# Two attentions at the end of a decoder: order of score passes, a causal maximum in another bank, and more identity products

**Profile.** How to read it: one execution, slowest core, us unless ns; L and a number is a source line. 1 busy time by engine, 2 the same in 40 slices (tenths; PEclk the granted TensorE clock), 3 DMA queues, 4 the chain that set the end, 5 groups by cost and what they waited for, 6 DMA issues and landing times. The chain is left out here.

```text
span 453.6 us, 10038 instructions; the slowest of 8 cores (447.9 to 453.6 us)
## 1 busy us (share of the span) xinstructions
PE 388.9 (86%) x3514; PEld 238.0 (52%) x3514; DVE 345.3 (76%) x1010; ACT 237.6 (52%) x481; POOL 209.3 (46%) x299
## 2 busy tenths in 40 slices
PE   2773585679999889999999889999998988998884
PEld 1441353243545435444445578888886753654443
DVE  5555775889898999898885359999999867756453
ACT  2256763639877786667667624444444404532341
POOL 4358755877247523031302149999999620401001
PEclk9955788799999999999999999999999999999998
DMA  5595635843361312230300054111111102101000
GB/s 145 157 212 102 204 89 138 165 98 111 92 155 52 96 29 59 60 83 9 94 3 25 1 155 112 48 48 54 62 52 46 37 12 71 36 1 35 1 1 12
DMA packets 46480, 33.59 MB, mean 74 GB/s; under 512 B 6840, under 2 KB 42570, under 8 KB 46304
## 3 DMA queue, kind: packets, MB, share of 16 engines
q1 hardware_dynamic: 44544, 32.15, 27.8%
q10 hardware_dynamic: 1888, 0.82, 0.7%
HBM read 21.08 MB, written 0.26 MB: 47 GB/s over the span
## 5 line engine op out<-in xcount | busy, mean ns | idle before, releaser
L1288 DVE CUSTOM_DVE_ANT_0 m_masked<-tail_banks,m_maskq 128x256 bf16<-128x256 f32 x192 | 68.7, 420 | 5.7 <-PE tail_banks L1439 5.1
L1161 ACT ACTIVATE m_E<-tail_banks 128x1024 f32<-128x1024 f32 x64 | 62.1, 1021 | 15.9 <-PE tail_banks L1473 15.7
L587 PE MATMUL tail_banks<-held_c_phi,xT 128*128 128x128 f32 x512 | 62.6, 275 | 0.4 <-PEq L882 0.4
L587 PEld LDWEIGHTS tail_banks<-held_c_phi,xT 128*128 128x128 f32 x512 | 61.1, 192 | 3.1 <-issue 0.6
L365 ACT ACTIVATE c_E<-tail_banks 128x1024 f32<-128x1024 f32 x32 | 32.8, 1024 | 48.8 <-PE tail_banks L473 46.8
L1105 ACT ACTIVATE m_W<-m_W,m_bs 128x128 f32<-128x128 f32 (+1 forms) x128 | 46.3, 445 | 11.0 <-POOL m_W L1019 7.4
L1019 POOL TENSOR_TENSOR m_W<-m_W,m_future 128x256 f32<-128x256 f32 x56 | 39.3, 738 | 16.4 <-DMA m_W<-gates_g_dram 16.4
L327 POOL TENSOR_TENSOR c_half_sum<-c_E 128x512 f32<-128x512 f32 x32 | 40.6, 1270 | 5.5 <-ACT c_E L365 3.1
L404 DVE TENSOR_REDUCE c_M<-tail_banks 128x128 bf16<-128x1024 f32 x32 | 37.4, 1169 | 2.6 <-PE tail_banks L587 2.6
L1473 PE MATMUL tail_banks<-m_maskk,held_identb 128*128 128x512 bf16 x128 | 38.8, 384 | 0.0
L1486 PE MATMUL tail_banks<-m_E,m_bV 128*32 128x256 f32 x512 | 33.2, 384 | 0.4 <-DVE m_mx L1288 0.3
(11 more groups left out here) (314 smaller groups left out, 797.9 us busy)
## 6 DMA issues: line engine op xcount, KB each, us to landing
m_W<-gates_g_dram SPq DMA_DIRECT2D x28, 256.0 KB, 5.4
c_We<-in_c_W SPq DMA_DIRECT2D x16, 256.0 KB, 2.8
m_bq<-m_bparts SPq DMA_DIRECT2D x48, 64.0 KB
m_bk<-m_bparts SPq DMA_DIRECT2D x48, 64.0 KB
m_aq<-m_aparts SPq DMA_DIRECT2D x48, 32.0 KB, 2.8
m_ak<-m_aparts SPq DMA_DIRECT2D x48, 32.0 KB, 2.4
xT<-in_xT SPq DMA_DIRECT2D x4, 256.0 KB, 7.5
x_all<-in_x SPq DMA_DIRECT2D x1, 1024.0 KB, 9.3
```

The source lines that it names most:

```text
L587: return pe.matmul(self.L[u % 3][:, b * P:(b + 1) * P], xT[:, b, tt * P:(tt + 1) * P], phi[:, c * P:(c + 1) * P], start=b % 4 == 0, stop=T ...
L1161: act.activation(E[:, (2 * g + kt) % 4, :, :], Sc[:, i, :].rearrange("p (j q) -> p j q", j=GJ), ACT.Exp, scale=SCALE).then_inc(pair_free[i ...
L1288: ins = dve.tensor_tensor_reduce(masked[:, at, c, :], src[:, c * S:(c + 1) * S], maskq[:, qt], 1.0, -3e38, ALU.add, ALU.max, mx[:, qt, col ...
```

**Starting point.**

- time, median of 3 runs: 455.82 us (455.79 to 457.79)
- profiled execution: its own time: 455.63 us
- its span on the slowest core (core 6): 453.6 us
- spans of the eight cores: 451.3, 450.4, 448.1, 449.3, 451.7, 447.9, 453.6, 450.3 us
- TensorE matmuls busy, of the span: 388.9 us, 86%
- VectorE / ScalarE / GpSimd busy: 76% / 52% / 46%
- d on core 6, from its first transpose to its norm: 371.1 to 412.9 us
- e on core 6, from its first transpose to its norm: 412.9 to 443.4 us

**Task.**

```python
# d: self attention, values 64 wide per head
cp = leaky_relu(x @ Wc.T + bc)
q, k, v = split(cp)                                # 128, 128, 1024 columns
attn = softmax(q @ k.T / sqrt(8))                  # per head, 256 x 256
x = layernorm(x + (x + leaky_relu(attn @ v @ Wo.T + bo)))
# e: causal cross attention on the context, values 8 wide per head
Q, K, V = x @ Wq.T + bq, ctx @ Wk.T + bk, ctx @ Wv.T + bv
scores = where(causal, Q @ K.T / sqrt(8), -inf)
x = layernorm(x + softmax(scores) @ V @ Wo.T + bo)
```

**Modification.**

- `AWAKE_NORM`, the identity products at the end of the mixture of experts while its norm is computed, goes from 2 to 4. Two new identity products (`AWAKE_TURN`) follow the transposes of x at the start of d and of e, and two more follow the query projection of e. `AWAKE_STACK` in e goes from 3 to 1.
- In the loop, unit 0 runs `by_query(2)` ahead of `by_key(0)`, like the other units.
- The context's projection moves from unit 1 of d to unit 0.
- In e the first maxima are computed for unit 1 (256 keys) and then for unit 0 (128 keys), and those of unit 0 go to the bank `O` and not to `Sc[:, 0]`. `by_key(0)` in e waits for the maxima only ahead of the products that subtract them.

```diff
--- before.py
+++ after.py
@@ -1779,7 +1779,7 @@
 Program = namedtuple("Program", "sync gpsimd scalar vector tensor normed")
 
 
-AWAKE_MOE, AWAKE_NORM, AWAKE_STACK, AWAKE_END = 6, 2, 3, {"d": 6, "e": 10}
+AWAKE_MOE, AWAKE_NORM, AWAKE_TURN, AWAKE_STACK, AWAKE_END = 6, 4, 2, 1, {"d": 6, "e": 10}
 
 
 def attention(nc, ctx, x_all, w, held, tag, ffn, context, stacks, banks, E, x_ready):
@@ -1831,9 +1831,15 @@
 
     sums = (Zc, A[:, 1, :])
 
+    first_units = (0, 1) if wide else (1, 0)
+
     def n_keys(qt):
 
         return P if causal and qt == 0 else S
+
+    def first_bank(u):
+
+        return O[:, 0, :] if causal and u == 0 else Sc[:, u, :]
 
     def pair(n):
 
@@ -1973,8 +1979,9 @@
 
             g, qt = u // TT, u % TT
             keys = n_keys(qt)
-            dve.wait_ge(max_full, u + 1)
-            src = Sc[:, min(u, 1), :].rearrange("p (f x) -> p f x", f=2)[:, :, 0:2 * keys]
+            dve.wait_ge(max_full, (first_units.index(u) if u < TT else u) + 1)
+            bank = first_bank(u) if u < TT else Sc[:, 1, :]
+            src = bank.rearrange("p (f x) -> p f x", f=2)[:, :, 0:2 * keys]
             dst = mx[:, qt, :].rearrange("p (f h) -> p f h", f=2)[:, :, 2 * g:2 * g + 2]
             dve.tensor_reduce(dst, src.rearrange("p f (c k) -> p f c k", c=2), AX.X, ALU.max)\
                 .then_inc(max_done, 1)
@@ -2000,7 +2007,7 @@
                               Rz[:, NG - 1, qs].unsqueeze(1).broadcast_to([P, C, P]), ALU.mult)\
                 .then_inc(on_done, 1)
 
-        for u in range(2):
+        for u in first_units:
             maximum(u)
         if wide:
             ffn.scaled(dve, 0)
@@ -2060,6 +2067,7 @@
                 pe.wait_ge(x_ready, tt + 1)
             mm = pe.transpose(x_bank[:, tt * P:(tt + 1) * P], x_all[:, tt, :], ident[:, :])
         mm.then_inc(x_turned, 1)
+        keep_awake(pe, AWAKE_TURN, Sc[:, 1, 512:1024])
         pe.wait_ge(xT_done, 1)
         if wide:
             pe.matmul(z_bank[1], held["d_wk"][:, :], xT[:, :], start=True, stop=True).then_inc(z_full, 1)
@@ -2091,17 +2099,23 @@
                                    start=False, stop=True, skip_group_check=True)
             mm.then_inc(max_full, 1)
 
+        def at_half(u, half):
+
+            return half * first_bank(u).shape[-1] // 2
+
         def first_maxima(u):
 
             keys = n_keys(u)
             for half in range(2):
                 pe.wait_ge(masked_done, (2 if wide else 1) * (half + 1))
-                mm = pe.matmul(Sc[:, u, 512 * half:512 * half + 2 * keys], z[:, 0, u * P:(u + 1) * P],
-                               masked[:, half, :, 0:keys], start=True, stop=not causal, skip_group_check=True)
+                at = at_half(u, half)
+                mm = pe.matmul(first_bank(u)[:, at:at + 2 * keys], z[:, 0, u * P:(u + 1) * P],
+                               masked[:, half, :, 0:keys], start=at % 512 == 0, stop=not causal, skip_group_check=True)
             if causal:
 
                 for half in range(2):
-                    dst = Sc[:, u, 512 * half:512 * half + 2 * keys].rearrange("p (c k) -> p c k", c=2)
+                    at = at_half(u, half)
+                    dst = first_bank(u)[:, at:at + 2 * keys].rearrange("p (c k) -> p c k", c=2)
                     mm = pe.matmul(dst[:, :, keys - P:keys], identb[:, :], held["causal_q"][:, u],
                                    start=False, stop=True, skip_group_check=True)
             mm.then_inc(max_full, 1)
@@ -2110,7 +2124,8 @@
 
             g, kt = n // TT, n % TT
             nq = P * len(queries(n))
-            pe.wait_ge(max_done, TT * g + TT)
+            if wide or n:
+                pe.wait_ge(max_done, TT * g + TT)
             if 0 < n < UNITS - 1:
                 pe.wait_ge(exp_done, n)
             for c in range(2):
@@ -2210,23 +2226,20 @@
             project_v(3)
             pe.wait_ge(stack_in, 2 * PAIRED_IN)
         else:
+            keep_awake(pe, AWAKE_TURN, Sc[:, 1, 512:1024])
             pe.wait_ge(z_done, NZ)
-            first_maxima(0)
-            first_maxima(1)
+            for u in first_units:
+                first_maxima(u)
             pe.wait_ge(part_done[0], 1)
             ffn.turn(pe, 0, Zc)
             keep_awake(pe, AWAKE_STACK)
             pe.wait_ge(stack_in, PAIRED_IN)
             pe.wait_ge(context.stack_in, PAIRED_IN)
         for n in range(UNITS):
-            if n == 0:
-                by_key(0)
-                by_query(2)
-            else:
-                if n + 2 < UNITS:
-                    by_query(n + 2)
-                by_key(n)
-            if n == 1 and wide:
+            if n + 2 < UNITS:
+                by_query(n + 2)
+            by_key(n)
+            if n == 0 and wide:
                 pe.wait_ge(v_done, NV)
                 context.project_k(pe, A[:, 0, :])
                 for tt in range(TT):
```

**Predicted.** TensorE was taken to bound d and e, through its idle stretches and its clock. The terms 1.3 + 0.7 + 0.8 = 2.8 us off 455.8 gave 453.0 us, range 451.8 to 454.7 us.

**Effect.** Faster: a run takes 0.64% less time than it did.

The changed kernel takes 454.14 us (median of 21 runs, 451.05 to 485.73) and the kernel before, run beside it, 456.8 us (21 runs, 452.94 to 502.88). The ratio is 0.9936, with a 95% interval of 0.9914 to 0.9958, so some 2.9 us of 455.8 are gone (1.9 to 3.9). Disturbed runs, which make the wide extremes, are left out of the ratio. The profiled execution took 451.78 us; its slowest core spans 449.7 us.

What follows compares the result with a forecast made beforehand.

Steps and rivals of the forecast that it cites:

- a term counted at nothing: In e, turned first maxima come some 0.6 us sooner, but the key pass also waits for spread queries: counted as nothing.
- d, taken as 1.3 us: At d's loop, query scores first and the moved context products fill TensorE's 1.4 us wait: 1.3 us off.
- e, taken as 0.7 us: In e's loop, query scores ahead of the first key pass close TensorE's 0.79 us wait for maxima: 0.7 us off.
- The clock, taken as 0.8 us: Around d's start, added identity products may prevent some 3.4 us at half clock: 1.0 us, counted at 0.8 us.
- The way to no gain that was named: Clock falls anyway, added products overrun d's wait by about 0.3 us, ScalarE or a transfer takes back gains: 456.2 us.

**Why the prediction was right, and which of its steps were not.**

**The number.** 453.0 us was predicted, from 451.8 to 454.7 us, with 0.60 on faster by over 0.5%. The measured ratio of 0.9936 means 2.9 us less (1.9 to 3.9), against the 2.8 us forecast; the median is 454.14 us. That the sum comes so close is partly luck: in e a term counted at nothing carried most of the gain in place of one that was counted too high, and the 0.8 us for the clock is not shown. The main cause of the gain is work on TensorE that was moved into its idle stretches at the start of the two attentions' loops and, in e, a shorter wait for the first maxima: d fell from 40.17 to 38.82 us and e from 30.60 to 29.92 us on every core whose clock stayed up. With the order, the context's projection and the first maxima changed but the old number of identity products, the kernel is faster too, by a ratio of 0.996 (0.9938 to 0.9982), or 1.8 us, against the 1.35 + 0.59 = 1.94 us that its stages show (e takes 30.01 us there, since three identity products ahead of its loop hold it up a little).

**d, taken as 1.3 us: right.** The step was that the query scores ahead of the first key pass let the maxima of unit 2 run beside it, and that the context's products fill what idle time is left. It measured 1.35 us. With the projection moved alone d took 39.24 us, a gain of 0.93 us, which is the length of those products; with the order changed alone it took 39.75 us, a gain of 0.42 us. The order alone is worth that little because the first exponentials then start later and TensorE waits for them too (of the wait of 1.4 us, 0.62 us for the maxima and 0.28 us for the exponentials were left); the projection fills both.

**e, taken as 0.7 us: the size was right, the reason wrong.** I put all of it down to the new order, which closes a wait of 0.79 us, and counted nothing for the turned first maxima, because a weight load named the transfer of the spread queries as what it had waited for. It is the other way round. With the first maxima as before and the rest of the change kept, e takes 30.40 us, so turning them round is worth 0.49 us: the long reduction, 1.22 us, no longer stands last, and the loop starts 4.73 instead of 5.22 us after the query's copy. The order shortens the loop, from its first product to the last copy of outputs, by only 0.19 us, from 17.62 to 17.43 us, since the key pass of unit 1 then waits 0.64 us for the first exponentials. The weight load was not held by the transfer either. In the kernel before, on core 6, the last of these copies was issued at 417.01 us, and they landed within at most 2.3 us, so by 419.3 us; the long reduction ended at 419.72, the weight load began at 419.84 and the product at 419.87, whose own row named the maxima. So the transfer was in some 0.5 us ahead of the maxima. With the maxima turned round, the copies are in by at most 4.66 us after the query's copy starts and the loop starts at 4.73 us: by this estimate the transfers leave little more to gain there.

**The clock, taken as 0.8 us: not shown.** The step was that the added identity products keep TensorE's clock up at the start of d and that this reaches the time. The first half is borne out at those places, in one profiled execution of each kernel. At the start of d the granted clock fell to 0.5 on 3 of 8 cores in each of the two kernels with the old number of these products, on 7 of 8 with none, and on none of 40 with the new number (five kernels, eight cores each). At e's first maxima it fell on 3 of 8 before, on 4 of 8 with none, on none of 40 with the new number, but also on none of 8 in the reordered kernel with the old number. Each of these drops cost 1.4 to 3.1 us on its core. The second half isn't borne out: with the new products alone in the kernel before, the ratio is 1.0006 (0.9978 to 1.0034); 0.8 us would be 0.9982, near its edge. The mean span of a core over the compared runs was 449.8 us with them and 449.9 us without, and the mean clock 0.9503 against 0.9504. In the kernel before each drop held the clock at half for 3.4 us and so took 1.7 us of it; the five drops fewer in d and e that the profiled executions of these two kernels show on eight cores would have raised the mean clock by 0.0024. So the clock that was kept there was lost elsewhere, or the profiled executions are not typical; which of the two is not shown. In the reordered kernel the new number gave a ratio of 0.9936 and the old one 0.996, with intervals that overlap. The sum of all three terms, 2.8 us, is inside what was measured, but so are the first two alone. Between nothing and about 1 us stays open. Without any of these products in these places, though, the reordered kernel took as long as the kernel before (ratio 1.0001, 0.9971 to 1.003), at a mean clock of 0.9476 against 0.9507. Two things work against the products. Some drops come later instead: at the end of d the clock fell on 7 of the 40 cores with the new number and on 1 of 16 with the old. And at half clock the products themselves lie on the path, as on core 2 of the changed kernel (chain; start us, us, what):

```profile
407.18 2.45 PE tail_banks L1855 x6
409.63 0.43 PE tail_banks L2068 x2
410.06 0.85 PE tail_banks L1855 x2
```

The six products after d's outputs, which the kernel had before too, take 2.45 us there, and the two new ones behind e's transposes (L2068) take 0.85 us in a wait for the copy of x that is otherwise 0.54 us long.

The Trainium skill, page "TensorE: Matmul & The Clock Gate", section "Part 1: The HAM clock gate", says that a gate set by a monitor of TensorE's activity lets half or all of the clock through, and that it runs free of the kernel, so that the same code can meet it differently from run to run. This case agrees for d and e of the profiled executions, from core to core of one execution: apart from the microsecond that holds a change the clock is at 0.50 or 1.00, and with the same instructions five cores of the kernel before kept it at the start of d and three lost it.

**The way to no gain that was named** was that the clock falls all the same and the products overrun the wait in d. The overrun was seen, though at the start of e and not of d: on core 2, as above, 0.85 us of products stood in a wait of 0.54 us, and the drop cost that core 0.8 us over d and e together. Of the rest, the exponentials took back most of what the order had closed in e, 0.64 of 0.79 us; the gain as a whole stayed.

**What to carry to other kernels.**

When an operation is moved into a wait, look for the next wait behind it: closing 0.79 us of waiting in e gave 0.19 us, and in d the order alone gave 0.42 of 1.4 us, since another engine's work (the exponentials) had been pushed back by the same move; only independent work of the right length (0.93 us) filled the rest. Where two reductions of different length stand ahead of a loop, start the long one first. Filler products on TensorE kept its clock up at the places where they stood, but compare their number by the time of the slowest core over many runs and not by the clock of one profile: from none to some was worth about 1.9 us here (the difference of two ratios, 1.0001 and 0.996, known to some 1.7 us), from some to more could not be measured.

**What the runs showed that I had not expected.**

- The stages are repeatable to 0.01 or 0.02 us between cores and executions whose clock stays up (d 38.81 to 38.83 us, e 29.91 to 29.93 us), while the cores of one execution arrive at d's start 4 to 6 us apart. A part of that can come from the first 100 us, of which the cores of the profiled executions before and after spend 34 to 44 us at half clock. Differences of 0.2 us in a stage can be read from single executions when the total can't show 1 us.
- The clock fell behind short idle stretches. With no identity products TensorE stood idle for 1.50 us ahead of d's transposes and 0.54 us behind them, and seven of eight cores went to half clock, core 0 for 6.8 us (0.3 + 6 + 0.5 by its microseconds).
- In one execution the last copies of the spread queries took 2.75 to 3.5 us to land, on every core, where they took 2.0 to 2.3 us in the kernels before and after, and then they, and not the maxima, set the start of e's loop.
